# Larger units of gathered and dense edge tiles, full-width pack products, and half sums for the in-degree in a graph layer

### Which function is being tuned?

```python
def _bn(x, gamma, beta):            # over all rows
    m = jnp.mean(x, axis=0); v = jnp.var(x, axis=0)
    return (x - m) * jax.lax.rsqrt(v + BN_EPS) * gamma + beta
e = relu(_bn(edge_attr @ ee_w1 + ee_b1, ee_g1, ee_bb1)) @ ee_w2 + ee_b2
h = x + segment_sum(e, dst, num_segments=N)
z = h + segment_sum(h[src], dst, num_segments=N)
z = relu(_bn(z @ mlp_w1 + mlp_b1, mlp_g1, mlp_bb1))
z = relu(_bn(z @ mlp_w2 + mlp_b2, mlp_g2, mlp_bb2))
out = layernorm(x + z)
```

### What was edited?

The edge stage adds the two halves of each group's one-hots on GpSimd, in bf16, and makes four count products of them instead of eight.

The mixed stage has 48 units of 34 tiles and a rest of 29. A unit has 24 gathered tiles, as four groups of 6 in windows of 64 nodes (before 7 in windows of 96), and 10 dense tiles, each in a window of 12 nodes (before 20). The source blocks come in 5 lists of 20, so a unit has 5 phases. In a phase TensorE makes the lists of 5 pairs of tiles (10 products of 240 columns, in a ring of three PSUM banks), then the 20 packs of the phase before, each a full 128x128 product with the ten tiles' counts side by side, then one group's gathered sum. A unit has ten narrow adds instead of one, and the gathers are 48 x 24 + 29 = 1181.

```diff
-DENSE = 2
-NARROW = 20
+NEAR = 64
+NARROW = 12
-LIST = 25
+LIST = 20
-GATHER = 7
-MIXED_TILES = GATHER + DENSE
+GATHER = 6
+STREAMS = 4
+DENSE = 10
+PAIRS = DENSE // 2
+PACKS = LIST // PAIRS
+MIXED_TILES = STREAMS * GATHER + DENSE
-MIXED = 184
+MIXED = 48
-RING = 4
+RING = 3
...
+                    def halve(i, u):
+                        pool.wait_ge(onehot_done, i * BODY + u + 1)
+                        wait(pool, sums_done, i * BODY + (u - 1))
+                        pool.tensor_tensor(halves[:, u % 2], onehot[:, u % 2, 0:GROUP_TILES // 2],
+                                           onehot[:, u % 2, GROUP_TILES // 2:], ALU.add).then_inc(halved, 1)
+                    def body(i, last=False):
                         for u in range(BODY):
-                            split(i, u)
+                            if not (last and u == BODY - 1):
+                                split(i if u < BODY - 1 else i + 1, (u + 1) % BODY)
+                            halve(i, u)
...
-                        for t in range(GROUP_TILES):
-                            pe.matmul(ps[:, 4 + 2 * (u % 2), WINDOW:2 * WINDOW], ones_bf[:],
-                                      onehot[:, u % 2, t, :].bitcast(BF16)[:, 1:2 * WINDOW:2],
-                                      start=(t == 0), stop=(t == GROUP_TILES - 1))
+                        pe.wait_ge(halved, g + 1)
+                        for t in range(GROUP_TILES // 2):
+                            pe.matmul(ps[:, 4 + 2 * (u % 2), WINDOW:2 * WINDOW], ones_bf[:], halves[:, u % 2, t, :],
+                                      start=(t == 0), stop=(t == GROUP_TILES // 2 - 1))
...
+                    def list_pair(s, v, c, k):
+                        p = c * PAIRS + k
+                        pe.wait_ge(matched, s * LISTED + p + 1)
+                        wait(pe, list_kept, bank_freed(s, p))
+                        for t in range(2):
+                            mm = pe.matmul(ps[:, LIST_BANKS[p % RING], t * LIST_COLS:(t + 1) * LIST_COLS],
+                                           low_match[:, v, 2 * k + t, :], match[:, k, t, :], start=True, stop=True)
                         mm.then_inc(listed, 1)
+                    def pack(s, v, c, k):
+                        if k == 0:
+                            pe.wait_ge(list_kept, s * LISTED + (c + 1) * PAIRS)
+                            if c == 0:
+                                wait(pe, splits_summed, s - 1)
+                                wait(pe, dense_added, (s - 1) * DENSE)
+                        for b in range(k * PACKS, (k + 1) * PACKS):
                             j = c * LIST + b
-                            q, at = j % 4, j * SPLITS * D
-                            mm = pe.matmul(ps[32 * q:32 * q + PITCH, QUARTERS_BANK, 0:SPLITS * D], counts[:, k, b, :],
-                                           h_split[:, at:at + SPLITS * D], start=(j < 4), stop=(j >= BLOCKS - 4),
-                                           tile_position=(0, 32 * q))
+                            mm = pe.matmul(ps[:, PACK_BANKS[v], 0:SPLITS * D], counts[(v * LISTS + c) % 2][:, b, :],
+                                           h_split[:, j * SPLITS * D:(j + 1) * SPLITS * D],
+                                           start=(j == 0), stop=(j == BLOCKS - 1))
...
                     def body(i, first=False):
+                        for v in range(2):
+                            s = i * 2 + v
                             for c in range(LISTS):
+                                for k in range(PAIRS):
+                                    list_pair(s, v, c, k)
+                                for k in range(PAIRS):
+                                    if c:
+                                        pack(s, v, c - 1, k)
+                                    elif not (first and v == 0):
+                                        pack(s - 1, 1 - v, LISTS - 1, k)
+                                if c < STREAMS:
+                                    sums(s * STREAMS + c, c, s)
+                                if c == 1 and not (first and v == 0):
+                                    fold(s - 1, 1 - v)
...
+                    def keep_pair(s, v, c, k):      # ScalarE
+                        p = c * PAIRS + k
+                        act.wait_ge(listed, s * LISTED + p + 1)
+                        if k == 0:
+                            wait(act, packed, s * LISTS + (c - 1))
+                        act.copy(counts[(v * LISTS + c) % 2][:, :, 2 * k * NARROW:2 * (k + 1) * NARROW].rearrange(
+                                     "p b (t w) -> p b t w", t=2),
+                                 ps[:, LIST_BANKS[p % RING], 0:2 * LIST_COLS].rearrange("p (t b w) -> p b t w", t=2, w=NARROW)
                                  ).then_inc(list_kept, 1)
...
+                    def unit(s, v, first=False, last=False):      # VectorE
+                        for c in range(LISTS):
+                            if c == 0 and not last:
+                                make_keys(s + 1, 1 - v)
+                            if c == 1 and not first:
+                                sum_splits(s - 1, 1 - v)
+                            if c:
+                                add_window(s * STREAMS + c - 1, c - 1, (s - 1) * DENSE + max(c - 2, 0) * PAIRS)
+                            if c < STREAMS - 1:
+                                make_onehot(s * STREAMS + c + 1, c + 1, tiles_at(s, c + 1))
+                            if c == STREAMS - 1:
+                                make_onehot((s + 1) * STREAMS, 0, tiles_at(s + 1, 0))
+                            for k in range(PAIRS):
+                                if c < LISTS - 1:
+                                    match_pair(s, v, c + 1, k)
+                                elif not last:
+                                    match_pair(s + 1, 1 - v, 0, k)
+                                if c == 0 and not last:
+                                    match_low(s + 1, 1 - v, k)
+                                if c in (2, 3) and not first:
+                                    add_dense(s - 1, 1 - v, (c - 2) * PAIRS + k, s * STREAMS + c)
```

More of the change, by code:

```diff
@@ L526, in split @@
                                            ea_high[:, u % 2, :].bitcast(F32), ALU.subtract).then_inc(parts_done, 1)
-                    for u in range(BODY):
-                        split(0, u)
-                    with pool.Fori(1, BODIES) as i:
-                        for u in range(BODY):
-                            split(i, u)
+                    def halve(i, u):
[4 more added lines that the diff above has]
+                    def body(i, last=False):
+                        for u in range(BODY):
+                            if not (last and u == BODY - 1):
+                                split(i if u < BODY - 1 else i + 1, (u + 1) % BODY)
+                            halve(i, u)
+                    split(0, 0)
+                    body(0)
+                    with pool.Fori(1, BODIES - 1) as i:
+                        body(i)
+                    body(BODIES - 1, last=True)
                 @block.tensor
@@ L699, in _ @@
                 dve.wait_ge(bits, 1)
[L700 to L704, removed]
+                near_base = base[:, GROUPS:GROUPS + NEAR_GROUPS].rearrange("p (h j) -> p h j", j=HALF_GATHER)
+                dense_base = base[:, DENSE_AT:].rearrange("p (h t) -> p h t", t=HALF_DENSE)
+                for j in range(HALF_GATHER):
+                    dve.tensor_tensor(gathered_rel[:, :, j, :], gathered_rel[:, :, j, :], near_base[:, :, j:j + 1]
+                                      .broadcast_to([P, 2 * MIXED, GATHER]), ALU.subtract)
+                dve.tensor_tensor(dense_rel, dense_rel, dense_base, ALU.subtract)
+                for r in range(REST_GROUPS):
+                    some = rest_rel[:, r * GATHER:min((r + 1) * GATHER, REST)]
+                    at = GROUPS + NEAR_GROUPS + r
+                    dve.tensor_scalar(some, some, base[:, at:at + 1], None, ALU.subtract)
                 lagging(dve, [combine, add_x, between, between, rest], slots=8)
@@ L753, in _ @@
                     with sp.Fori(1, MIXED_BODIES) as i:
[L754 to L761, removed]
+                        for v in range(2):
+                            for u in range(STREAMS):
+                                sp.wait_ge(gathered[u], (i * 2 + (v - 1)) * (16 * GATHER))
+                            load(i, v)
+                    for u in range(STREAMS):
+                        sp.wait_ge(gathered[u], (MIXED - 1) * (16 * GATHER))
+                    sp.dma_start(idx[:, 0, 0:REST], a["src_tiles"][:, MIXED * STREAMS * GATHER:
+                                                                   MIXED * STREAMS * GATHER + REST]
                                  ).then_inc(idx_in[0], 16)
@@ L765, in _, with gather @@
                 def _(pool):
-                    def body(i):
[L767 to L775, removed]
```

(165 more changed lines are left out.)

226 lines of the change are left out of this document (118 added, 108 removed).

### Where does the old version spend its time?

How to read it: one execution, slowest core, us unless ns; L and a number is a source line. 1 busy time by engine, 2 the same in 40 slices (tenths; PEclk the granted TensorE clock), 3 DMA queues, 4 the chain that set the end, 5 groups by cost and what they waited for, 6 DMA issues and landing times. The chain is left out here.

```text
span 2504.1 us, 79124 instructions
## 1 busy us (share of the span) xinstructions
PE 2196.8 (88%) x29440; PEld 1667.0 (67%) x29440; DVE 1940.1 (77%) x3008; ACT 648.5 (26%) x1189; POOL 1588.8 (63%) x1586
## 2 busy tenths in 40 slices
PE   3699999999968989999989999989999989999873
PEld 3699999999935666666666666666666666666532
DVE  5788888888888777777777777777777777777578
ACT  0022222222162222222222222222222222222176
POOL 3044444444387777777777777777777777777604
PEclk6799999999988999999999999999999999999885
DMA  5433333333252111111111111111111111111105
GB/s 143 158 99 94 101 98 95 101 96 96 88 188 56 53 53 53 53 53 53 53 53 53 53 53 53 53 53 53 53 53 53 53 53 53 53 53 53 44 26 179
DMA packets 96880, 183.68 MB, mean 73 GB/s; under 512 B 44996, under 2 KB 46676, under 8 KB 96654
## 3 DMA queue, kind: packets, MB, share of 16 engines
q1 hardware_dynamic: 51969, 97.47, 13.1%
q0 software_dynamic: 41376, 84.82, 12.3%
q10 hardware_dynamic: 3506, 1.04, 0.3%
HBM read 170.40 MB, written 12.80 MB: 73 GB/s over the span
## 5 line engine op out<-in xcount | busy, mean ns | idle before, releaser
L774 POOL DMA_INDIRECT table<-h_scratch,idx x1288 | 1215.5, 944 | 397.3 <-issue 391.3
L894 DVE TENSOR_TENSOR table<-ps,keys 128x1000 bf16<-128x1000 f32 x736 | 829.5, 1190 | 0.0
L811 PE MATMUL ps<-table,counts 128*32 128x384 bf16 x18400 | 781.9, 326 | 31.4 <-DVE summed L917 26.6
L811 PEld LDWEIGHTS ps<-table,counts 128*32 128x32 bf16 x18400 | 537.9, 97 | 293.6 <-ACT counts L855 115.7
L855 ACT CAST counts<-ps 128x500 bf16<-128x500 f32 x736 | 370.7, 590 | 1245.1 <-PE ps L798 1245.1
L524 POOL TENSOR_TENSOR ea_parts<-table 128x512 fp32r<-128x512 f32 x208 | 265.3, 1276 | 355.8 <-PE ps L540 286.2
L822 PE MATMUL ps<-table 128*128 128x96 f32 x2586 | 330.1, 280 | 124.6 <-DMA table<-h_scratch,idx 124.6
L822 PEld LDWEIGHTS ps<-table 128*128 128x128 f32 x2586 | 303.6, 192 | 191.7 <-issue 148.1
L555 PE MATMUL ps<-table 128*128 128x96 f32 x3328 | 415.0, 278 | 0.0
L555 PEld LDWEIGHTS ps<-table 128*128 128x128 f32 x3328 | 389.2, 193 | 0.0
L798 PE MATMUL ps<-table,low_match 128*128 128x500 bf16 x1472 | 343.5, 375 | 20.3 <-DVE table L894 20.0
(11 more groups left out here) (146 smaller groups left out, 1210.3 us busy)
## 6 DMA issues: line engine op xcount, KB each, us to landing
table<-in_edges_t SPq DMA_DIRECT2D x416, 128.0 KB, 2.5
table<-h_scratch,idx POOLq DMA_INDIRECT x1293
table<-in_edges SPq DMA_DIRECT2D x26, 512.0 KB, 4.6
table<-in_x_t SPq DMA_DIRECT2D x48, 256.0 KB, 2.9
h_scratch<-table SPq DMA_DIRECT2D x24, 256.0 KB, 2.0
out<-table SPq DMA_DIRECT2D x24, 256.0 KB, 2.0
idx<-in_src_tiles SPq DMA_DIRECT2D x92, 7.0 KB
table<-in_dst_mixed SPq DMA_DIRECT2D x1, 837.0 KB
```

The costliest lines, as they stand in the source:

```text
L774: pool.indirect_dma_start(rows[:, u, t * D:(t + 1) * D], None, h_dram, bass.IndirectOffsetOnAxis(ap=idx[:, u // 2, k:k + 1], axis=0)).then ...
L811: mm = pe.matmul(ps[32 * q:32 * q + PITCH, QUARTERS_BANK, 0:SPLITS * D], counts[:, k, b, :], h_split[:, at:at + SPLITS * D], start=(j < 4) ...
L894: dve.tensor_tensor(match[:, k], ps[:, 0, 0:LIST_COLS].unsqueeze(1).broadcast_to([P, DENSE, LIST_COLS]), keys[:, u % 2, c, :].unsqueeze(2) ...
```

### How long did it take before?

| what | value |
|---|---|
| time, median of 3 runs | 2504.16 us |
| the profiled execution | 2505.9 us, span 2504.1 us |
| PE / DVE / ACT / POOL busy, share of the span | 88% / 77% / 26% / 63% |
| 260 to 460 us (edge stage): PE, DVE, POOL busy | 200.0, 176.8, 94.8 us of 200, TensorE clock 1.00 |
| 1200 to 1600 us (mixed stage): PE, DVE, ACT, POOL busy | 361.4, 299.0, 92.6, 302.4 us of 400, clock 1.00 |
| list copies on ACT (L855), same stretch | 184 of 590 ns |
| one-hots of 7 tiles on DVE (L872), 128x672 | 46 of 852 ns |
| window adds (L905) and narrow adds (L912) on DVE | 46 of 255 ns, 46 of 176 ns |

### What was predicted before the run?

GpSimd's gathers bound the mixed stage before, and TensorE, at 30.5 us a unit, slightly after; TensorE was full in the edge stage. 2504 - 128 (mixed) - 21 (edge) = about 2355 us, range 2318 to 2440.

### What happened to the run time?

Run time went down by 6.0%.

The kernel after the change takes 2352.83 us (2350.05 to 2355.21, four runs), before 2504.02 us. The ratio is 0.9396, with a 95% interval of 0.9379 to 0.9412: 151 us or 6.0% less. The profiled execution has a span of 2353.1 us against 2504.1. One run of the kernel before, taken beside the fifth experiment, lasted 5677.74 us and stands in no ratio.

A forecast was written before the change was run, and what follows sets the result against it.

The forecast's parts named there:

- the main term: Mixed stage: GpSimd sets the pace at 1.246 us a gather; 1181 gathers instead of 1293, a gain of 128 us.
- TensorE becomes the new limit, slightly above GpSimd: Mixed stage: a unit takes TensorE about 28 us plus 2.5 us of waits, 30.5 us, against GpSimd's 29.9.
- The parts: TensorE's mixed-stage unit: packs 16 to 17 us, list products about 5.5, gathered tiles about 5.3, fold 0.3.
- The wait for ScalarE in a ring of three banks: Mixed-stage lists: pairs four and five wait for ScalarE's 590 ns copy, some 0.5 us a phase, 2.5 us a unit.
- The length of the mixed stage: 48 units and the rest's last gathers end after about 1483 us, before 1611: a gain of 128 us.
- VectorE and these adds stay off the path: Mixed stage: VectorE, with comparisons, one-hots and ten narrow adds, needs 24 to 27 us a unit and stays below.
- The edge stage: Four count products instead of eight should save 0.18 us a group; expected 0.1 us a group, 21 us in all.
- the doubt that VectorE and GpSimd would take back half: Edge stage: VectorE has only 0.33 us idle and GpSimd gets half sums, so 0.1 us a group expected, not 0.18.
- GpSimd's half sum: Edge stage: the half sums add 1.0 to 1.2 us to GpSimd, beside its split of 1.28 us.

The follow-up runs named there:

- the fifth experiment: The changed kernel with ScalarE copying half of each pair's columns and one of each group's six gathers left out: 2260.89 us, ratio 0.9027.

### Why was the prediction right?

The forecast was 2355 us (2318 to 2440), faster with a chance of 0.88; measured were 2352.83 us against 2504.02. The mechanism of the main term held. That the total came within 3 us is luck: the mixed stage gave less than forecast, the edge stage and the set-up more, and these errors cancel.

**The main cause.** Before the change GpSimd set the pace of the mixed stage: 1293 gathers at 1.246 us each are 1611 us of the 1621 that the stage took. With one gather in seven left out of the old kernel and all products kept, it took 2369.9 us (one run) and not 2505.6. The change needs 1181 gathers, as it sums 480 tiles through dense products and not 368, and TensorE can follow, since a full-width pack of ten tiles (163 ns) costs it about what four quarter-width packs of two tiles did (4 x 42 ns). The stage went from 1621.0 to 1516.5 us, and these 104.5 us are the larger part of the 151.

**TensorE becomes the new limit, slightly above GpSimd: right.** The forecast had 30.5 us for TensorE against 29.9 for GpSimd for a unit of 24 gathered and 10 dense tiles, in five phases; measured were 30.85. With a sixth of the gathers left out of the changed kernel it took 2352.4 us, within the spread of its 2352.8. The parts, forecast and measured: packs (the products of the counts with h) 16 to 17 and 16.25 us, list products (which make the counts) about 5.5 and 5.0 without waits, gathered sums 5.3 and 5.1, fold 0.3 and 0.28. The products were so put at about 28 us and took 26.6; the waits were put at 2.5 us and took 4.2. The unit is only 0.35 us off because these two errors partly cancel.

**The wait for ScalarE in a ring of three banks: right in kind, too small.** In each phase the last two of five pairs of list products wait until ScalarE has copied a bank free. The forecast gave this 0.5 us a phase; it is 0.85 (ten list products occupy 1.85 us where they stream at 0.1 us each). The profile puts 22.5 of the 31.2 us of idle time ahead of the list products, from 1200 to 1600 us, down to ScalarE's copies. With copies of half the columns the wait fell by 0.41 us a phase. In the changed kernel that alone saved 27 us (2325.6 us), since the gathers then need 1475 us and GpSimd sets the pace again; with a sixth of the gathers left out as well it saved 92 us (2260.9 us). That the other 0.44 us of a phase is ScalarE's too is not shown.

**The length of the mixed stage: mis-sized.** The forecast had the last gather end 1483 us after the first instead of 1611, a gain of 128. From the first gather to the end of the last the trace has 1614 us before and 1502 after, a gain of 112. Of the 19 us by which 1502 lies above 1483, 48 x 0.35 = 17 are the longer units. What follows the last gather was not in the sum, and it grew by 7.7 us: the last unit's ten narrow adds, where a unit had one before, follow each other at 0.85 us for 0.17 us of work, and nothing covers them there. So the stage, 1621.0 us before and 1516.5 after, gained 104.5 us. Inside the stage the forecast that VectorE and these adds stay off the path held: TensorE waited 2.4 us in 400 for VectorE's comparisons.

**The edge stage: mis-sized the other way.** The forecast was 21 us, on the doubt that VectorE and GpSimd would take back half of the 0.18 us a group. They took nothing back that the runs show: a group fell from 2.69 to 2.52 us, and with the eight count products put back alone the kernel took 2389.9 us, 37 us more. Of that gain the two traces have 31 us between the first feature product and the first gather. GpSimd's half sum took 1.0 us, as forecast, and still fits beside its 1.28 us split.

**The set-up stage: not foreseen.** 14 us came from a load that the sum had no term for. The load of the destinations has 99 rows after the change and had 93, with nearly the same bytes (841.5 and 837.0 KB), and it let VectorE go 14 us earlier. The old kernel with this load padded to 96 rows took 2490.3 us against 2505.1. The Trainium skill, page "DMA: Bandwidth & Descriptors", section "Why a DMA increments its semaphore by 16 and not by 1", says that such a copy is spread over the largest number of engines, at most 16, that divides the slowest dimension of its source and of its destination. By that rule 93 rows go over 3 engines, 99 over 11 and 96 over 16; no run here counts the engines. The measured order agrees: the reduction that waits for the load starts at 32.9, 18.8 and 17.9 us.

In sum, the mixed stage gave 24 us less than forecast, the edge stage about 10 us more, and the set-up and the last stages 15 us that were not in the forecast.

### What carries over to other kernels?

Count the issue time between an engine's records and not only its busy share: GpSimd showed 63% busy over the span and was the limit of the longest stage, at 0.94 us busy in every 1.25. When work is moved from the engine that sets the pace to one just below it, write out the new unit of the second engine term by term, with the waits of every small ring, because the gain ends where it crosses. And look at the row counts of loads that a diff reshapes in passing: 93 rows took 14.7 us longer than 96 here.

### What did the runs show of the hardware?

- An indirect DMA of 128 rows of 512 bytes cost GpSimd 1.25 us from start to start (0.944 us busy and 0.30 us of issue) where nothing else held it; its busy time had the same mean, 943 or 944 ns, in each kernel whose groups are shown.
- Full 128x128 bf16 products of 384 columns with new weights each time followed each other at 163 ns with the weight loads hidden; with four quarter-width products side by side the pace was 42 ns each, so both forms used TensorE alike.
- A narrow add, ahead of which the kernel loads a base register and waits for the add before it, cost VectorE 0.17 us of work and 0.85 us from start to start when nothing else stood between two of them; behind a comparison of 0.66 us only 0.35 us of idle time was left.
- A load of 837 KB in 93 rows held its reader until 32.9 us, and the same load padded to 96 rows (864 KB) until 17.9 us.
